# First layernorm by tile, expert weights spread in 2-KB pieces, permutation matrices on ScalarE

**Profile.** How to read it: one execution, slowest core, us unless ns; L and a number is a source line. 1 busy time by engine, 2 the same in 40 slices (tenths; PEclk the granted TensorE clock), 3 DMA queues, 4 the chain that set the end, 5 groups by cost and what they waited for, 6 DMA issues and landing times.

```text
span 103.7 us, 2515 instructions; the slowest of 8 cores (100.7 to 103.7 us)
## 1 busy us (share of the span) xinstructions
PE 96.3 (93%) x930; PEld 76.0 (73%) x930; DVE 67.2 (65%) x190; ACT 59.4 (57%) x111; POOL 19.6 (19%) x48
## 2 busy tenths in 40 slices
PE   5997999999999999999999999999539999999990
PEld 2376788777876656668987656768449999989980
DVE  5529894697968898682889995441650328889301
ACT  0350657797583839735998989972010299991000
POOL 5030310102999930103000104000000110100000
PEclk9999999999999999999999999999985999999999
DMA  1898990000000000000000026669200000010001
GB/s 54 143 298 290 327 331 28 9 0 0 0 6 0 0 6 3 0 6 0 3 0 0 19 93 173 149 178 183 40 0 0 0 9 0 0 50 0 6 0 51
DMA packets 4252, 6.37 MB, mean 61 GB/s; under 512 B 624, under 2 KB 3728, under 8 KB 3984
## 3 DMA queue, kind: packets, MB, share of 16 engines
q1 hardware_dynamic: 3440, 4.37, 15.0%
q10 hardware_dynamic: 800, 1.84, 6.3%
HBM read 5.91 MB, written 0.29 MB: 60 GB/s over the span
## 4 chain that ended last, share of the span: by engine, by line
PE 69%; DMA 12%; SPq 10%; DVE 2%; issue 2%; ACT 1%; DVEq 0%
PE ring L1075 13%; PE sums_ps L1092 10%; SPq L653 9%; DMA SMALL<-in_small 6%; DMA WB<-by_expert 5%; PE sums_ps L903 5%; PE ring L879 4%; PE ring L976 4%; PE ring L894 3%; PE sums_ps L935 3%; PE ring L1082 2%; PE ring L889 2%; PE ring L874 2%; PE ring L989 2%; PE ring L979 2%
## 5 line engine op out<-in xcount | busy, mean ns | idle before, releaser
L1239 DVE TENSOR_REDUCE MXR<-ring 128x2 f32<-128x256 f32 (+3 forms) x32 | 24.6, 816 | 3.9 <-PE ring L879 3.9
L793 ACT ACTIVATE PT<-ring 128x768 f32<-128x768 f32 (+1 forms) x24 | 20.4, 881 | 3.2 <-PE ring L894 3.1
L1092 PE MATMUL sums_ps<-WDN,HID 128*128 128x128 f32 x128 | 16.9, 286 | 0.0
L1092 PEld LDWEIGHTS sums_ps<-WDN,HID 128*128 128x128 f32 x128 | 15.9, 200 | 0.8 <-issue 0.8
L835 ACT ACTIVATE HID<-ring 128x512 f32<-128x512 f32 x18 | 10.4, 595 | 2.5 <-PE ring L1075 2.1
L903 PE MATMUL sums_ps<-PT,VA 128*32 128x256 f32 (+1 forms) x192 | 11.1, 350 | 0.0
L1075 PE MATMUL ring<-XH,WUH 128*128 128x256 f32 x36 | 10.9, 301 | 0.0
L839 ACT ACTIVATE HID<-HID 128x512 f32<-128x512 f32 x18 | 10.5, 623 | 0.1
L1075 PE MATMUL ring<-XL,WUH 128*128 128x256 f32 x36 | 10.1, 280 | 0.0
L1294 DVE TENSOR_TENSOR HID<-HID,WB 128x512 f32<-128x512 f32 x8 | 5.5, 692 | 7.0 <-DMA WB<-by_expert 7.0
L1075 PE MATMUL ring<-XH,WUL 128*128 128x256 f32 x36 | 10.0, 279 | 0.0
(11 more groups left out here) (157 smaller groups left out, 176.3 us busy)
## 6 DMA issues: line engine op xcount, KB each, us to landing
WB<-by_expert SPq DMA_DIRECT2D x16, 128.0 KB, 3.9
HID<-in_up SPq DMA_DIRECT2D x1, 1152.0 KB, 13.4
WDN<-in_down ACTq DMA_DIRECT2D x1, 1152.0 KB, 13.3
X<-in_x SPq DMA_DIRECT2D x1, 256.0 KB, 6.5
out<-X1S SPq DMA_DIRECT2D x2, 128.0 KB, 1.7
ROWS<-in_rows ACTq DMA_DIRECT2D x1, 224.0 KB, 6.0
WSM<-in_wsm ACTq DMA_DIRECT2D x1, 194.0 KB, 6.0
SMALL<-in_small SPq DMA_DIRECT2D x1, 136.0 KB, 5.7
```

What stands on the lines that cost most here:

```text
L793: ins = act.activation(PT[:, m % NPT, 2 * (j % 2):2 * (j % 2) + 2, 0:cols], pair("exp", *k)[:, :, 0:cols], ACT.Exp, scale=SCALE)
L1092: ins = pe.matmul(dsum[:, WIN * w + P * i:WIN * w + P * i + P], HID[:, w, u, WIN * n + P * i:WIN * n + P * i + P], WDN[:, j, :], start=(u ...
L1239: ins = dve.reduce_max(MXR[:, i, pair_heads(j)], pair("max", *k)[:, :, at:at + cols], AX.X)
```

**Timings so far.**

- median of 3 runs: 106.16 us (105.32 to 106.2)
- the profiled execution: 105.47 us
- its span, slowest core (core 4): 103.7 us
- spans of all cores: 100.7 to 103.7 us
- TensorE busy: 96.3 us (93%)
- VectorE busy: 67.2 us (65%)
- ScalarE busy: 59.4 us (57%)
- GpSimd busy: 19.6 us (19%)

**Task.**

```python
x = L0_attn_x                                   # (4, 1024, 128) float32
x = x + attention(layernorm(x), W_attn, W_proj) # 16 heads of 8; keys and values are sums over
                                                # blocks of 4, 8, ... tokens, and a tail
x = x + ffn(layernorm(x), ...)                  # one call over all tokens

# ffn: 32 experts of 64 hidden units, top 6 by groups, and a shared expert of 256
h = relu(einsum('th,eih->tei', x, up_w)) ** 2
h = h * combine[:, :, None]                     # (tokens, 32) routing weights
moe_out = einsum('tei,ehi->th', h, down_w)
out = moe_out + relu(x @ shared_up_w.T) ** 2 @ shared_down_w.T
```

**Change tried.** The layernorm of window 0 runs by tile: x comes in two loads on each of two queues, and statistics, variance and reciprocal deviation are tasks of one tile each. The four permutation matrices and the copy of the transposed normalized tokens (`xne`) move from VectorE to ScalarE. The spreading of the routing weights is one transfer for each unit of four experts, with 2 KB read for each partition, where it was two transfers with pieces of 1 KB; the experts are placed in another order in the weights for that. The planner's durations and its table of priorities differ too, so the order on every engine is another.

```diff
-LANDING = (("x0", 4.8), ("cst", 0.9), ("wsm", 1.2), ("small", 0.7), ("rows", 1.3), ("x1", 1.0), ("rows1", 0.6), ("wpg", 0.4), ("up", 5.6), ("down", 1.3))
+LANDING = (("x00", 4.1), ("x01", 0.6), ("cst", 1.5), ("wsm", 1.3), ("small", 0.7), ("rows", 0.7), ("x1", 0.8), ("wpg", 0.8), ("rows1", 0.3), ("up", 6.5), ("down", 0.8))
...
-PACES = (("ld", "x0"), ("stats", 0), ("var", 0), ("rstd", 0))
+PACES = (("ld", "x00"), ("stats", 0, 0), ("var", 0, 0), ("rstd", 0, 0))
...
+def norm_parts(w):
+
+    return [(i,) for i in range(WT)] if w == 0 else [()]
...
-        put(("perm", g), "dve", 0.41, ("ld", "small"), ("ld", "wsm"))
+        put(("perm", g), "act", 0.49, ("ld", "small"), ("ld", "wsm"))
...
-        put(("stats", w), "dve", 0.9, ("ld", f"x{w}"))
-        put(("var", w), "dve", 0.6, ("stats", w))
-        put(("rstd", w), "pool", 0.96, ("var", w))
+        for part in norm_parts(w):
+            put(("stats", w, *part), "dve", 0.45 if part else 0.9, ("ld", f"x0{part[0]}" if part else "x1"))
+        for part in norm_parts(w):
+            put(("var", w, *part), "dve", 0.36 if part else 0.6, ("stats", w, *part))
+            put(("rstd", w, *part), "pool", 0.7 if part else 0.96, ("var", w, *part))
...
-        put(("xne", w), "dve", 0.33, ("xnt", w))
+        put(("xne", w), "act", 0.29, ("xnt", w))
...
-                put(("bc", w, u), "sp", 1.0, ("cst", w))
+                put(("bc", w, u), "sp", 1.2, ("cst", w))
...
-SWITCH = {("rows", "full"): 0.12, ("rows", "columns"): 0.05, ("full", "rows"): 0.1}
+SWITCH = {("rows", "full"): 0.12, ("rows", "columns"): 0.14, ("full", "rows"): 0.1, ("full", "columns"): 0.1, ("columns", "full"): 0.1}
...
-TOGETHER, BOTH = 0.15, 0.08
+TOGETHER, BOTH = 0.3, 0.04
...
-        by_expert = nc.dram_tensor("by_expert", [NE, WIN], f32, kind="Internal").ap()
+        by_expert = nc.dram_tensor("by_expert", [NU - 1, 2, 2, WIN], f32, kind="Internal").ap()
...
-            sp.dma_start(X[0:P // 2, 0:half, :], a["x"][0:P // 2, 0:half, :]).then_inc(s_ld["x0"], 16)
+            for i in range(WT):
+                sp.dma_start(X[0:P // 2, 2 * i:2 * i + 2, :], a["x"][0:P // 2, 2 * i:2 * i + 2, :]).then_inc(s_ld[f"x0{i}"], 16)
...
-                    for half in range(2):
-                        e0 = 2 * UNIT_CHUNKS[u][0] + half
-                        sp.dma_start(WB[64 * half:64 * half + 64, u - 1, :].rearrange("p (n t) -> p n t", n=2),
-                                     by_expert[e0:e0 + 3:2, :].partition_broadcast(INTER)).then_inc(s_wb[u], 16)
+                    sp.dma_start(WB[:, u - 1, :], by_expert[u - 1].rearrange("h n t -> h (n t)").unsqueeze(1).to_broadcast([2, INTER, BANK])).then_inc(s_wb[u], 16)
...
-            act.dma_start(X[P // 2:, 0:2 * WT, :], a["x"][P // 2:, 0:2 * WT, :]).then_inc(s_ld["x0"], 16)
+            for i in range(WT):
+                act.dma_start(X[P // 2:, 2 * i:2 * i + 2, :], a["x"][P // 2:, 2 * i:2 * i + 2, :]).then_inc(s_ld[f"x0{i}"], 16)
...
+                elif kind == "perm":
+
+                    g, = k
+                    act.wait_ge(s_ld["wsm"], 16)
+                    act.wait_ge(s_ld["small"], 16)
+                    ins = act.activation(PERM[:, g, :, :].rearrange("p a r -> p (a r)"), SMALL[:, 0:4 * P], ACT.Copy, scale=group_sel[:, g:g + 1])
...
-    up = np.concatenate([d["L0_ffn_up_w"].reshape(NE * INTER, C), d["L0_ffn_shared_up_w"]], 0).T
+    placed = np.arange(NE).reshape(NU - 1, 2, 2).transpose(0, 2, 1).reshape(-1)
+    up = np.concatenate([d["L0_ffn_up_w"][placed].reshape(NE * INTER, C), d["L0_ffn_shared_up_w"]], 0).T
```

More of the change, by code:

```diff
@@ L136, in work @@
     for w in range(NW):
-        put(("stats", w), "dve", 0.9, ("ld", f"x{w}"))
-        put(("var", w), "dve", 0.6, ("stats", w))
-        put(("rstd", w), "pool", 0.96, ("var", w))
+        for part in norm_parts(w):
[3 more added lines that the diff above has]
+            put(("rstd", w, *part), "pool", 0.7 if part else 0.96, ("var", w, *part))
         for i in range(WT):
-            put(("apply", w, i), "dve", 0.51, ("rstd", w))
+            put(("apply", w, i), "dve", 0.51, ("rstd", w, *norm_parts(w)[-1 if w else i]))
         put(("xs", w), "pe", 1.15, ("apply", w, 0), ("cstf", 0))
-        put(("xc", w), "pool", 0.7, ("var", w), ("tlg", 1))
+        put(("xc", w), "pool", 0.7, ("var", w, *norm_parts(w)[-1]), ("tlg", 1))
         put(("xcT", w), "pe", 0.45, ("xc", w), ("cstf", 0), ("aT", w))
@@ L155, in work @@
                 eng = evac_engine(w, t)
-                put(("rep", w, gp, t), "pe", 0.74 if eng == "act" else 0.63, ("low", w, t), ("perm", 2 * gp + 1), ("ld", "rows" if w == 0 else "rows1"))
+                put(("rep", w, gp, t), "pe", 0.72 if eng == "act" else 0.62, ("low", w, t), ("perm", 2 * gp + 1), ("ld", "rows" if w == 0 else "rows1"))
                 put(rows_task(w, gp, t), eng, 0.49 if eng == "act" else 0.63, ("rep", w, gp, t), ("ld", "rows" if w == 0 else "rows1"))
@@ L162, in work @@
         put(("tq", w), "pe", 2 * f32mm(P), ("xne", w), ("ld", "wsm"))
-        put(("tlg", w), "dve", 0.75, ("tkve", w), ("tq", w))
+        put(("tlg", w), "dve", 0.78, ("tkve", w), ("tq", w))
         for g in range(NG):
@@ L287 @@
 BIAS = {
[3 rows of a table removed]
[L291 to L322, removed]
@@ L323 @@
-    ('up', 1, 4): -175.8, ('var', 0): 64.3, ('var', 1): -22.8, ('vch', 0): -351.7, ('vch', 1): -3.1, ('vev', 0): -75.1, ('vev', 1): 192.1,
-    ('vr', 0): 177.4, ('vr', 1): -142.6, ('vs', 0): 26.5, ('vs', 1): -54.1, ('wb', 1): 104.3, ('wb', 1, 0): 11.8, ('wb', 1, 1): -130.7,
-    ('wb', 1, 2): -118.1, ('wb', 1, 3): 71.2, ('whigh', 0): -12.5, ('whigh', 1): -20.3, ('whigh', 2): 81.4, ('whigh', 3): -10.0, ('whigh', 4): 145.5,
-    ('whigh', 5): -235.6, ('wlow', 0): 58.8, ('wlow', 1): -34.1, ('wlow', 2): -151.6, ('wlow', 3): -83.9, ('wlow', 4): 62.9, ('wlow', 5): 66.1,
@@ L327 @@
-    ('wpc', 0): -32.8, ('wr', 0): 46.1, ('wr', 1): 45.8, ('x1', 0): 99.4, ('x1', 1): 112.5, ('x1s', 0): -40.2, ('x1s', 1): -42.6, ('x512', 0): 27.1,
-    ('x512', 1): -26.4, ('xc', 0): 142.3, ('xc', 1): 6.3, ('xcT', 0): 28.9, ('xcT', 1): -197.6, ('xhe', 0): -43.2, ('xhe', 1): 110.3,
-    ('xle', 0): 74.9, ('xle', 1): 80.5, ('xne', 0): 13.3, ('xne', 1): -39.4, ('xnt', 0): -67.4, ('xnt', 1): -67.3, ('xs', 0): 172.3, ('xs', 1): 70.6,
-    ('xse', 0): -18.4, ('xse', 1): 52.8, ('yst', 0): -71.8, ('yst', 1): 27.5,
[3 rows of a table added]
@@ new lines @@
+    ('comb', 0): -60.8, ('comb', 1): -23.6, ('cst', 0): -120.8, ('cstf', 0): -30.9, ('dn', 0): -224.1, ('dn', 0, 0): -58.2, ('dn', 0, 1): -20.3,
+    ('dn', 0, 2): -2.2, ('dn', 0, 3): -114.6, ('dn', 0, 4): 135.8, ('dn', 1): -148.2, ('dn', 1, 0): -108.6, ('dn', 1, 1): -28.1, ('dn', 1, 2): -7.6,
+    ('dn', 1, 3): -171.0, ('dn', 1, 4): -21.0, ('et', 0): 20.6, ('et', 1): -294.1, ('exp', 0): 144.6, ('exp', 0, 0): 124.7, ('exp', 0, 1): -52.0,
+    ('exp', 0, 2): 30.7, ('exp', 0, 3): 30.2, ('exp', 1): -628.6, ('exp', 1, 0): 65.5, ('exp', 1, 1): -238.1, ('exp', 1, 2): 70.1,
@@ new lines @@
+    ('exp', 1, 3): 279.2, ('expa', 0): -28.1, ('expa', 0, 0): 71.9, ('expa', 0, 1): 98.5, ('expa', 0, 2): 122.1, ('expa', 0, 3): -74.5,
+    ('expa', 1): -164.4, ('expa', 1, 0): 47.5, ('expa', 1, 1): 31.7, ('expa', 1, 2): 23.7, ('expa', 1, 3): -53.1, ('experts', 0): 66.5,
+    ('experts', 1): 57.1, ('fin', 0): 34.4, ('fin', 1): -28.8, ('ghigh', 0): -257.2, ('glow', 0): 226.6, ('groups', 0): -146.9, ('groups', 1): 517.3,
+    ('groups2', 0): 5.0, ('groups2', 1): -47.6, ('had', 0): 697.4, ('had', 0, 0): 108.8, ('had', 0, 1): -39.5, ('had', 0, 2): 92.8,
@@ new lines @@
+    ('had', 0, 3): -162.6, ('had', 0, 4): 199.9, ('had', 1): -73.0, ('had', 1, 0): -35.1, ('had', 1, 1): 33.0, ('had', 1, 2): -310.1,
+    ('had', 1, 3): 0.2, ('had', 1, 4): 93.8, ('high', 0): 80.7, ('high', 1): 91.5, ('identr', 0): -32.7, ('logits', 0): 111.2, ('logits', 1): -196.2,
+    ('low', 0): 95.8, ('low', 1): -58.6, ('mT', 0): -232.2, ('mT', 0, 0): -2.2, ('mT', 0, 1): -279.1, ('mT', 1): 94.7, ('mT', 1, 0): -86.6,
+    ('mT', 1, 1): 156.0, ('madd', 1): -54.5, ('madd', 1, 0): 19.1, ('madd', 1, 1): -37.0, ('max', 0): -7.5, ('max', 0, 0): 99.5,
@@ new lines @@
+    ('max', 0, 1): -391.2, ('max', 0, 2): -32.3, ('max', 0, 3): -233.7, ('max', 1): -251.1, ('max', 1, 0): 513.8, ('max', 1, 1): -88.3,
+    ('max', 1, 2): -402.3, ('max', 1, 3): 26.5, ('mfin', 0): 31.0, ('mfin', 0, 0): 85.9, ('mfin', 0, 1): 114.8, ('mfin', 1): -0.1,
+    ('mfin', 1, 0): 87.4, ('mfin', 1, 1): -263.2, ('oT', 0): -241.0, ('oT', 1): 47.0, ('oevac', 0): 134.0, ('oevac', 1): 46.3, ('pace', 0): 617.1,
+    ('pace', 1): 115.2, ('pace', 2): 110.3, ('pace', 3): -191.6, ('pairs', 0): 27.5, ('pairs', 1): -40.1, ('perm', 0): 18.5, ('perm', 1): 216.8,
@@ new lines @@
+    ('perm', 2): -88.7, ('perm', 3): 380.4, ('pj', 0): 46.8, ('pj', 1): -430.6, ('pjT', 0): -15.0, ('pjT', 1): 237.0, ('proj', 0): -18.5,
+    ('proj', 1): -41.1, ('pv', 0): -151.1, ('pv', 0, 0): 45.0, ('pv', 0, 1): -122.8, ('pv', 1): -1503.5, ('pv', 1, 0): -51.2, ('pv', 1, 1): -157.7,
```

(73 more changed lines are left out.)

**After the run.** The edit cost 29.6% of the run time.

The changed kernel takes 138.43 us (median of 4 runs, 136.89 to 140.28) against 106.14 us before: a ratio of 1.296, 95% interval 1.283 to 1.308, so some 32 us slower. The profiled execution took 139.19 us, the span of its slowest core, core 5, is 137.3 us.

The account below looks back on a forecast made before the run. The prediction took TensorE to bound the kernel, busy nearly throughout. 106.16 us, less 1.0 at the start, 2.0 at the handover after attention and 0.2 for the clock, gave 103.0 us, range 101.0 to 105.3.

Parts of the forecast that it names:

- Moving the same bytes in larger pieces should end by about 70 us: Handover after attention: expert-weight spreads in larger pieces end by about 70 us, so the transpose waits only for 1.4 us of normalization.
- the larger term of the sum: Handover after attention, where TensorE idles 2.8 us: 2.0 us to be won, since other cores idle less there.
- Eight issues halve the issuing, to about 5.2 us: Handover after attention: eight issues of 256 KB replace 16 taking 10.4 us; about 5.2 us if each still takes 0.6 us.
- The normalization of the attention output would no longer wait for the spreads: Handover after attention: VectorE waits for the last three spreads before normalizing output transposed by 72.2 us; that wait should go.
- I count 1.0 us: Start: about 1.1 us of waiting goes, perhaps 0.5 us more by splitting the layernorm, against later projection weights; 1.0 us net.
- The clock: forecast to recover: Handover after attention: the stretch at a granted clock of 0.82 on the slowest core probably shrinks, worth 0.2 us.
- The strongest way to the other side: Wider spreads land no sooner and reordered queues open new ScalarE waits: 1.5 us more, 107.6 us; slower by over 1% 0.08.

**Why the prediction was wrong.**

**What made the kernel slower.** The spread of the routing weights over the partitions became one DMA whose DRAM side is two rows, each repeated 64 times. Such a transfer runs on 2 of the 16 DMA engines: it moved 49 GB/s at a DMA share of 0.13 (2/16), where the kernel before moved 149 to 183 GB/s in slices of its profile. The 2 MB of spreads took 46.2 us from first issue to last landing in place of 15.1 us, and VectorE, which works in order, waited 40.9 us for them in place of 7.0, with everything of the second attention window queued behind. Putting that one transfer into the kernel before, with nothing else of the change but the expert placement that goes with it, gave 139.5 us; taking it out of the changed kernel, with two transfers of 64 partitions, gave 102.8 us, against 104.9 to 106.4 us of the kernel before on that chip; keeping one transfer of the same size but with an outer extent of 64 on the DRAM side (the two rows inside, the repeat outside) gave 103.6 us, against 104.8 and 106.1 us of the kernel before on another chip. With an outer extent of 4 the rate was 98 GB/s at a share of 0.26 and the time 118.6 us.

The Trainium skill, "DMA: Bandwidth & Descriptors", section "Why a DMA increments its semaphore by 16 and not by 1", says that the number of DMA engines is the largest one up to 16 that divides the size of the slowest dimension of both access patterns. By that rule the destination's 128 partitions allow 16, and the source's 2, 4 and 64 rows give 2, 4 and 16 engines. The three shares measured here, 0.13, 0.26 and up to 0.99, agree.

**"Moving the same bytes in larger pieces should end by about 70 us": the step that failed.** On it rested the larger term of the sum, 2.0 us. The prediction took the rate from the transfers of the kernel before and changed only the count of issues. It read the number of elements and the piece size from the diff, and not the order of the dimensions. The new source was written `[2, INTER, BANK]`, the old one a broadcast over 64 partitions with the rows inside; that difference was in view. The last landing came at 113.0 us, 46.2 us after the first issue, where the forecast amounts to 10.5 us. With 64 outermost the last of eight spreads landed 11.9 us after the first issue (11.4 to 12.4 us over the eight cores), so there the forecast was short by 1 to 2 us only.

**"Eight issues halve the issuing, to about 5.2 us."** On 2 engines it failed in another way: from the third on an issue took 3.7 to 7.4 us, at the pace of the transfers, and the eight took from 66.8 to 91.6 us to be started. On 16 engines eight issues took 5.0 us.

**The normalization of the attention output would no longer wait for the spreads.** In the changed kernel it waited longer: it came after the third product, at 86.8 us. The fixed order put it after three spreads, not eight, which is worth something only if three spreads land early. In the one-transfer kernel with outer extent 64 it ran at 73.6 us, and TensorE had 1.88 us of work in the 2 us from 73 to 75. With two transfers for each unit it ran still sooner, at 71.1 us on the core shown, where it had run at 75.2 us:

```profile
70.53 0.69 DVE L1305 TENSOR_TENSOR HID<-HID,WB 128x512 f32<-128x512 f32 x1 [1.33 <-DMA WB<-by_expert]
71.14 0.41 DVE L1271 TENSOR_TENSOR VW<-VW,ring 128x256 f32<-128x256 f32 x1
```

There the sixteen issues took as long as before. So what frees the attention output is VectorE's new order, three products ahead of it in place of eight, and not a sooner landing of the whole set, on which the prediction built this gain. The waiting did go, under a condition that the changed kernel did not meet. The prediction also took 2.0 us because other cores idle less in that phase; of core 7 this is not so (TensorE busy for 5.08 of the 8 us from 72 to 80, against 5.23 us on the slowest core).

**"I count 1.0 us" at the start: right in kind.** That was the gain from the layernorm by tile. The first matmul of its result came at 7.05, 7.23, 8.88 and 7.69 us on cores 0, 1, 4 and 5, where it had come at 9.91, 9.07, 8.96 and 9.45 us: 1.6 us sooner in the mean of these, and of all eight. On some cores what ends the wait is another thing now. In the timeline of core 5 of the changed kernel:

```profile
7.69 0.59 PE L971 MATMUL ring<-CST,XN 128*128 128x192 f32 x2 [1.89 <-ACT CST L753]
```

TensorE waits 1.89 us for ScalarE's copy of the constants, not for the permutation matrices on VectorE. If all of it reaches the end, this is 1 to 2% of the kernel; no run has this part alone, and it vanishes beside 32 us.

**The clock: forecast to recover, it fell further.** In the stretch from 72 to 80 us the mean granted clock was 0.82 before and 0.71 after, and from 80 to 95 us it was 0.50, the 1.2 GHz level, with TensorE busy for 8.1 of 15 us. Within the wait this shows no cost, since TensorE waits there for VectorE's products; behind it, the six router matmuls and the 36 expert matmul pieces took longer. The kernel before, then the changed one, in their chains of waits:

```profile
83.75 0.57 PE ring L1054 x6
84.32 4.30 PE ring L1075 x36
```

```profile
113.86 1.47 PE ring L1070 x6
115.33 6.41 PE ring L1091 x36
```

So some 3 us are paid after the spreads are in. This low clock goes with the wait: the same order with two fast transfers ran at 1.0 on all cores in the profiled execution. One stretch at a low clock did not come from the wait. Core 5 of the changed kernel was at the 1.2 GHz level from 55 to 62 us, before the first spread was issued and with TensorE busy throughout:

```profile
55.00:62.00 7.00, 7.00 (x41) 6.21 (x42) 4.70 (x29) 4.65 (x6) 0.45 (x2) 0.52 0.00 0
```

In the same stretch core 6 was partly at that level, and the other six cores stayed at 1.0. Core 5's first spread was issued at 66.8 us, on the others it was issued at 63.0 to 65.6 us. What lowered the clock there is not shown.

**The strongest way to the other side** (the prediction's own case for a slower kernel) was ScalarE's new work and wider spreads that land "no sooner", with 107.6 us. The place was right, the size was not: nothing in it allowed for spreads that take three times as long. ScalarE's work cost nothing that shows, since the changed order with two transfers took 102.8 us. That this is close to the 103.0 us predicted does not confirm the sum: there the spreads are issued as slowly as before, and what each part of the change is worth was not measured apart.

**What to carry to other kernels.**

Before merging two DMAs into one, look at the outermost dimension on both sides, and above all on the DRAM side of a broadcast: with 2 or 4 there most of the DMA engines had nothing to do, with 64 all of them worked; other extents were not tried with one transfer. `[2, 64 (repeated), row]` and `[64 (repeated), 2, row]` move the same bytes, and here the kernel took 137 to 138 us with the first and 103.6 us with the second; if the data has to lie in another order for it, order the weights on the host. A flat GB/s line at a DMA share of a few sixteenths (here 0.13 and 0.26) is the mark of it in a profile. And to free one engine from a wait it can be enough to put fewer of the awaited pieces ahead of its next task.

**What the runs showed of the hardware that was not expected.**

- One DMA engine moved 24.5 GB/s with 2-KB pieces, worked out from 49 GB/s with an outer extent of 2 and 98 GB/s with 4. With an outer extent of 64 and a share of 0.99 the rate was 368 GB/s in one stretch of 2 us, 23 GB/s for each of 16; in another stretch of the same transfers it was 154 GB/s at a share of 0.98. So a full share does not mean the full rate; what held the engines there is not shown.
- A queue that is behind blocks its issuer: the first two issues of 256 KB took 0.6 us, the third 3.9 us, and those from the fourth on 3.7 to 7.4 us, in the mean 5.4 us, which is the time in which 256 KB move at 49 GB/s. So the length of an issue in the timeline can be that of the transfers ahead of it.
- Doubling the piece from 1 KB to 2 KB in the kernel before, with transfers of 128 KB, changed issue to last landing only from 14.6 to 13.8 us in the mean of the eight cores. Halving the number of issues, in the changed order, changed it from 13.9 to 12.0 us: the issuer, at 0.6 us for each transfer, sets part of the pace. The third spread did not come sooner by it (7.2 us after the first issue with eight transfers, 6.8 us with sixteen, each on its slowest core).
